# A macaron layer on one core: three phases instead of mixed units, combine weights broadcast by DMA, scores taken twice

## The diff under test

The units are no longer mixed with attention: all four first feed-forward units run as one software pipeline of 36 chunks, then attention as a pipeline of 16 groups of 128 queries (four per sequence), then the second four units. `TIMELINE` lists the slots, and tables say in which slot each step of layer norm, routing and projection stands.

- A chunk passes gate, up, SiLU (one table function, no Tanh), product with up, product with the combine weight (six chunks of nine on GpSimd, two on VectorE, none for the shared one), high part (ScalarE), remainder (GpSimd) and down, spread over six slots, in a ring of eight buffers. All down products are now three float32r ones.
- The combine weights go to DRAM transposed and come back by one DMA per chunk that broadcasts each expert's row to 64 partitions.
- The scores are taken twice. The first has queries on partitions, 32 queries against 96 keys of four heads each per quarter, with the mask as extra rows of the product; only its row maximum is used. The maxima are transposed on VectorE and written by DMA as two rows (high part, remainder) of the queries. The second has keys on partitions, with mask and maximum as rows of the contraction, so that the exponential gives the probabilities as the product with the values wants them.
- Queries and keys go through DRAM to be laid out in the partitions; query and key parts are no longer made by repeated projections.

The core of the diff:

```diff
-            with eng.Fori(3, 5) as u:
+HID_LAG, HI_LAG, LO_LAG, DOWN_LAG = 3, 4, 5, 6
+def timeline():
+    order = [(FFN1, s) for s in range(PASS)]
+    late = [(FFN1, s) for s in range(PASS, SLOTS)]
+    for t in range(NG + 3):
+        order.append((ATTN, t))
+        order += late[2 * t:2 * t + 2]
+    order += [(FFN2, 0), (ATTN, NG + 3)]
+    order += [(FFN2, s) for s in range(1, SLOTS)]
+    return order
...
-                    pe.matmul(c_bank(attn, e)[:], sel[:, e, :], comb_t[:], start=True, stop=True).then_inc(c_psum, 1)
+            def combine_weights(r):
+                sp.wait_ge(comb_t_done, r + 1)
+                sp.dma_start(comb_dram[r % 2], comb_t[:]).then_inc(comb_stored, 16)
+                sp.wait_ge(comb_stored, 16 * (r + 1))
+                for e in range(NP2):
+                    if r > 0:
+                        wait_hid(sp, CH * (r - 1) + e)
+                    sp.dma_start(c_all[:, e], comb_dram[r % 2, 2 * e:2 * e + 2].unsqueeze(1)
+                                 .to_broadcast([2, M, SEQ])).then_inc(c_in[e], 16)
...
-                    act.activation(th[:, e % 2], g_bank(u, attn, e)[:], ACT.Tanh, scale=0.5).then_inc(tanh_done, 1)
+                act.activation(ring[:, n % RING], pG[:, n % 2], ACT.Silu).then_inc(silu_done, 1)
+                dve.tensor_tensor(ring[:, n % RING], ring[:, n % RING], pU[:, n % 2], ALU.mult).then_inc(gu_done, 1)
+                pool.tensor_tensor(ring[:, n % RING], ring[:, n % RING], c_all[:, n % CH], ALU.mult)\
+                    .then_inc(hid_pool, 1)
+                act.activation(hid_hi[:, n % HILO], ring[:, n % RING], ACT.Copy).then_inc(hi_done, 1)
+                pool.tensor_tensor(hid_lo[:, n % HILO], ring[:, n % RING], hid_hi[:, n % HILO].bitcast(F32),
+                                   ALU.subtract).then_inc(lo_done, 1)
...
-                    pe.matmul(bank[:], ident_bf[:], mask[:, mask_kind(i):mask_kind(i) + 1, :]
-                              .to_broadcast([P, 4, P]), start=True, stop=False)
-                    pe.matmul(bank[:], q_rep[:, h, i, :, :].rearrange("p c q -> p (c q)"),
-                              k_diag[:, :, ks:ks + P], start=False, stop=True).then_inc(s_psum, 1)
-                        ins = pe.transpose(pT[:, P * s:P * (s + 1)], prob[:, i % 2, 4 * h + s, :], ident[:])
+                    ins = pe.matmul(pG[:, b, 0:4 * W32], q_rep[:, g // 2, i % (B32 // 2)].rearrange("p c q -> p (c q)"),
+                                    k_diag[:, g // 2, i % (B32 // 2)].rearrange("p j k -> p (j k)"),
+                                    start=True, stop=True)
+                pe.matmul(pU[:, i % 2], k_t[:, 2 * g + b], q_t[:, n % 2, 8 * heads:8 * heads + 8, 64 * b:64 * (b + 1)],
+                          start=True, stop=True).then_inc(st_psum, 1)
+                act.activation(probs[:, n % 2, i], pU[:, i % 2], ACT.Exp).then_inc(exp_done, 1)
...
+            def max_rows(n):
+                pool.wait_ge(m_t_done, n + 1)
+                wait(pool, st_psum, 4 * (n - 1))
+                for part in range(2):
+                    pool.dma_start(q_t[KQ - 2 + part:KQ - 1 + part, n % 2].bitcast(F32)
+                                   .rearrange("p h t -> p (h t)").rearrange("p (r q) -> p r q", q=32),
+                                   max_t[part:P:2, n % 2]).then_inc(m_in[n % 2], 16)
...
+                dve.tensor_reduce(neg_max[:, :, 2 * h:2 * h + 2].rearrange("p j b -> p b j"),
+                                  pG[:, :, 0:4 * W32].rearrange("p b (j k) -> p b j k", j=4), AX.X, ALU.max,
+                                  negate=True).then_inc(max_done, 1)
...
+            for slot in TIMELINE:
+                kind, t = slot
+                if kind == ATTN and t < NG:
+                    scores(t, 0)
+                if kind == ATTN and 0 <= t - 4 < NG:
+                    output_to_rows(t - 4)
+                if kind == ATTN and 0 <= t - 2 < NG:
+                    key_scores(t - 2, 0)
+                    key_scores(t - 2, 1)
+                if kind == ATTN and t < NG:
+                    scores(t, 1)
...
+                if kind == ATTN and 0 <= t - 3 < NG:
+                    weighted_values(t - 3)
```

More of the change, by code:

```diff
@@ L34 @@
 UNITS = 2 * NB
[L35 to L57, removed]
@@ new lines, with on_dve, pool_hids, dve_hids @@
+Q_SPREAD = {(FFN1, 32): (0, 0), (FFN1, 34): (0, 1), (ATTN, 3): (1, 0), (ATTN, 4): (1, 1), (ATTN, 7): (2, 0),
+            (ATTN, 8): (2, 1), (ATTN, 11): (3, 0), (ATTN, 12): (3, 1)}
+PROJECT = {(ATTN, 7): 0, (ATTN, 11): 1, (ATTN, 15): 2, (ATTN, 19): 3}
+DVE_HID = (2, 6)
+def on_dve(n):
+    return n % CH in DVE_HID
+def pool_hids(n):
+    return sum(1 for m in range(n + 1) if m % CH < NP2 and not on_dve(m))
+def dve_hids(n):
+    return sum(1 for m in range(n + 1) if on_dve(m))
+FIRST_DELAY = (3, 2, 2, 1, 1)
@@ new lines, in chunks, with slot, windows, macaron @@
+def chunks(kind, s, lag):
+    if kind == ATTN:
+        return []
+    first = PASS if kind == FFN2 else 0
+    def slot(n):
+        return n - first + lag + (FIRST_DELAY[n] if lag and n < len(FIRST_DELAY) else 0)
+    return [n for n in range(first, first + PASS) if slot(n) == s]
+def windows(row, start, count, step, width):
+    return bass.AP(tensor=row.tensor, offset=row.offset + start, ap=[list(row.ap[0]), [step, count], [1, width]])
+def macaron(nc, x, wg, wu, wd, gk, gbias, wq, wkv, wf, bias_in, ones_in, ident_in, tri_in, mask32_in, qrows_in,
+            krows_in, out):
@@ L216, in macaron @@
[L216 to L228, removed]
@@ L309, in _ @@
[L309 to L316 removed]
+            sp.dma_start(gk_raw[:], gk).then_inc(gk_in, 16)
@@ new lines, in _ @@
+            for i in range(3):
+                sp.dma_start(third(wd_raw, i), third(wd, i)).then_inc(wd_in[i], 16)
+            def combine_weights(r):
[7 more added lines that the diff above has]
+                                 .to_broadcast([2, M, SEQ])).then_inc(c_in[e], 16)
@@ new lines, in load_k_diag, with load_q_stage @@
+            def load_k_diag(a, h):
+                sp.wait_ge(k_stored, 48 * (a + 1))
+                if a > 0:
+                    sp.wait_ge(s_psum, 2 * (G4 * (a - 1) + 2 * h + 2))
+                for j in range(4):
+                    sp.dma_start(k_diag[PARTS * j:PARTS * (j + 1), h, :, j, :].bitcast(F32),
+                                 windows(k_dram[a % 2], 32 * h * B32 // 2, B32 // 2, 32, W32))\
+                        .then_inc(k_diag_in[h], 16)
+            def load_q_stage(a):
+                sp.wait_ge(q_stored, 48 * (a + 1))
+                wait(sp, q_rep_done, 2 * a)
+                rows = q_dram[a % 2].rearrange("(c j) r t -> j r c t", j=4)
+                for j in range(4):
+                    sp.dma_start(q_stage[PARTS * j:PARTS * (j + 1)].bitcast(F32), rows[j]).then_inc(q_stage_in, 16)
@@ new lines, in _ @@
+            for h in range(2):
+                rows = k_diag[4 * PARTS:P, h].bitcast(F32).rearrange("p b j k -> p (b j) k")
+                edge = slice(0, 4) if h == 0 else slice(4 * (B32 // 2 - 1), 4 * B32 // 2)
+                inner = slice(4, 4 * B32 // 2) if h == 0 else slice(0, 4 * (B32 // 2 - 1))
+                sp.dma_start(rows[:, edge], mask32_dram[:, 2 * h:2 * h + 1].to_broadcast([32, 4, W32]))\
+                    .then_inc(rows_in, 16)
+                sp.dma_start(rows[:, inner], mask32_dram[:, 1:2].to_broadcast([32, 4 * (B32 // 2 - 1), W32]))\
+                    .then_inc(rows_in, 16)
@@ new lines, in _ @@
+            sp.wait_ge(pads_in, 16)
+            store_q(0)
+            store_k(0)
+            combine_weights(3)
+            load_k_diag(0, 0)
+            load_q_stage(0)
+            load_k_t(0, 0)
+            load_q_t(0)
+            load_k_t(0, 1)
+            load_q_t(1)
+            load_k_diag(0, 1)
+            load_k_t(0, 2)
+            load_k_t(0, 3)
+            for t in range(NG):
+                a, g = divmod(t, G4)
+                nxt = a + 1 < NB
+                if g == 0 and nxt:
+                    store_q(a + 1)
+                if g == 1 and nxt:
+                    store_k(a + 1)
+                if g == 2 and nxt:
+                    load_k_diag(a + 1, 0)
+                    load_q_stage(a + 1)
+                if g == 0 and a > 0:
+                    load_k_diag(a, 1)
+                if t > 1:
+                    load_q_t(t)
+                if g == 2 and nxt:
+                    load_k_t(a + 1, 0)
+                if g == 3 and nxt:
+                    load_k_t(a + 1, 1)
+                if g == 0 and a > 0:
+                    load_k_t(a, 2)
+                if g == 1 and a > 0:
+                    load_k_t(a, 3)
@@ new lines, in _ @@
+            pool.wait_ge(w_hi_done, 7)
+            pool.tensor_tensor(third(wd_lo, 0), third(wd_raw, 0), third(wd_hi, 0).bitcast(F32), ALU.subtract)\
+                .then_inc(w_lo_pool, 1)
+            for slot in TIMELINE:
+                kind, t = slot
+                if slot in X_STATS:
+                    rstd_of(X_STATS[slot])
```

(247 more changed lines are left out.)

1398 lines of the change are left out of this document (557 added, 841 removed).

## The computation

```python
def ffn(x):                                   # 16 routed experts of width 64, one shared expert of 128
    scores = sigmoid(x @ gate_kernel)         # choice: scores + gate_bias, 2 of 4 groups, then 4 experts
    combine = 2.5 * w / (sum(w) + 1e-20)      # w: chosen scores at the 4 chosen experts, 0 elsewhere
    inter = silu(x @ w_gate[e]) * (x @ w_up[e])
    y = sum_e combine[:, e] * (inter @ w_down[e])
    return y + (silu(x @ sw_gate) * (x @ sw_up)) @ sw_down
def attn(x):                                  # 16 query heads of 8, one key and one value head
    logits = (q @ k.T) / sqrt(8)              # kept where |query - key| <= 32, else -1e30
    return softmax(logits) @ v @ Wf.T + bf
x = x + 0.5 * ffn(layernorm(x))
x = x + attn(layernorm(x))
x = x + 0.5 * ffn(layernorm(x))
```

## The kernel as it stood

| | before |
|---|---|
| timed runs, median (lowest to highest) | 363.77 us (362.63 to 366.31) |
| profiled execution: time, span | 366.69 us, 364.9 us |
| TensorE busy | 336.8 us (92%) |
| VectorE busy | 278.2 us (76%) |
| ScalarE busy | 236.2 us (65%) |
| GpSimd busy | 172.6 us (47%) |
| chain that ended last, shares | PE 68%, DVE 14%, ACT 10%, issue 6%, POOL 1%, DMA 1% |
| bytes moved by DMA | 5.21 MB |
| mean granted TensorE clock | 0.967 |

### One profiled run, no edit

One profiled execution on the slowest core, in us unless ns is written; L12 is line 12 of the kernel. 1 busy time (PEld: TensorE's weight loads), 2 busy tenths in 40 slices (PEclk: granted clock), 3 DMA queues, 4 the chain that ended last, 5 costly groups with the idle time before them and its releaser, 6 DMA issues.

```text
span 364.9 us, 6327 instructions
## 1 busy us (share of the span) xinstructions
PE 336.8 (92%) x1760; PEld 228.2 (63%) x1760; DVE 278.2 (76%) x757; ACT 236.2 (65%) x626; POOL 172.6 (47%) x171
## 2 busy tenths in 40 slices
PE   6869879799999999999999999999999899996995
PEld 2547557457676567676568766557766557764762
DVE  3876977999869859969958878957967956597552
ACT  2525625345988865888866888866798874541541
POOL 5435375733763343862533872523752425641452
PEclk9869989989999999999999999999999999996999
DMA  7600000000000000000000000000010000100101
GB/s 235 186 1 0 3 0 0 0 4 0 0 2 2 2 0 2 2 2 0 4 0 0 0 0 0 0 0 2 0 31 2 2 0 2 29 2 0 31 0 29
DMA packets 6439, 5.21 MB, mean 14 GB/s; under 512 B 1162, under 2 KB 5900, under 8 KB 6412
## 3 DMA queue, kind: packets, MB, share of 16 engines
q1 hardware_dynamic: 6412, 4.89, 4.3%
HBM read 3.84 MB, written 1.05 MB: 13 GB/s over the span
## 4 chain that ended last, share of the span: by engine, by line
PE 68%; DVE 14%; ACT 10%; issue 6%; POOL 1%; DMA 1%; DVEq 0%; ACTq 0%; POOLq 0%
PE pT L1070 7%; PE pO L1080 4%; PE pY L964 4%; ACT prob L492 4%; PE pA L1038 4%; PE pS L1113 3%; PE pU L925 3%; PE pS L1111 3%; PE pU L926 3%; PE pU L927 3%; PE pG L925 3%; PE pG L926 3%; PE pS L925 3%; PE pG L927 3%; PE pS L926 2%
## 5 line engine op out<-in xcount | busy, mean ns | idle before, releaser
L393 POOL TENSOR_TENSOR hid_hi<-hid,one 128x512 fp32r<-128x512 f32 x36 | 37.6, 1044 | 90.1 <-DVE hid L806 85.7
L492 ACT ACTIVATE prob<-pS,neg_max 128x128 f32<-128x128 f32 x256 | 73.2, 377 | 5.4 <-DVE neg_max L812 4.7
L384 POOL TENSOR_TENSOR hid<-gu,c_sb 128x512 f32<-128x512 f32 x32 | 41.1, 1286 | 45.2 <-ACT c_sb L543 29.1
L812 DVE TENSOR_REDUCE neg_max<-pS 128x4 f32<-128x512 f32 x64 | 43.8, 684 | 9.2 <-PE pS L1113 8.9
L473 ACT ACTIVATE th<-pG 128x512 f32<-128x512 f32 x54 | 32.6, 603 | 27.6 <-PE pG L927 26.9
L782 DVE SCALAR_TENSOR_TENSOR sg<-th,pG 128x512 f32<-128x512 f32 x54 | 36.5, 677 | 16.4 <-ACT th L473 16.2
L396 POOL TENSOR_TENSOR hid_lo<-hid,hid_hi 128x512 fp32r<-128x512 f32 x36 | 46.3, 1285 | 2.8
L484 ACT ACTIVATE prob_t<-pT 128x512 f32<-128x512 f32 x64 | 38.9, 607 | 11.8 <-PE pT L1070 11.8
L1070 PE MATMUL pT<-ident,prob 128*128 128x128 f32 x256 | 38.9, 275 | 5.4 <-ACT prob_t L484 5.4
L964 PE MATMUL pY<-hid,wd_sb 128*128 128x512 f32 x72 | 37.8, 620 | 0.4 <-POOL hid L384 0.4
L1113 PE MATMUL pS<-k_diag,q_rep 128*128 128x512 f32 x64 | 37.3, 582 | 0.0
(11 more groups left out here) (217 smaller groups left out, 791.1 us busy)
## 6 DMA issues: line engine op xcount, KB each, us to landing
X<-x SPq DMA_DIRECT2D x4, 256.0 KB, 7.2
out<-X SPq DMA_DIRECT2D x3, 256.0 KB, 2.3
wg_raw<-wg SPq DMA_DIRECT2D x1, 576.0 KB, 3.9
wu_raw<-wu SPq DMA_DIRECT2D x1, 576.0 KB, 4.8
wd_sb<-wd SPq DMA_DIRECT2D x1, 576.0 KB, 6.7
sel_raw<-sel_in SPq DMA_DIRECT2D x1, 512.0 KB, 5.6
out<-X SPq DMA_DIRECT2D x2, 128.0 KB, 1.9
mask_raw<-mask_in SPq DMA_DIRECT2D x1, 192.0 KB
```

The source lines that it names most:

```text
L384: pool.tensor_tensor(hid[:, e % HIDS, :], gu[:, e % 2, :], c_sb[:, e % 2, :], ALU.mult)\
L393: pool.tensor_tensor(hid_hi[:, e % HIDS, :], hid[:, e % HIDS, :], one[:].to_broadcast([P, SEQ]), ALU.mult).then_inc(hid_hi_done, 1)
L492: ins = act.activation(prob[:, i % 2, s, :], (pS0, pS1)[h][:, P * (s % 4):P * (s % 4 + 1)], ACT.Exp, bias=neg_max[:, s:s + 1])
L812: dve.tensor_reduce(neg_max[:, 4 * h:4 * h + 4], (pS0, pS1)[h][:].rearrange("p (s k) -> p s k", s=4), AX.X, ALU.max, negate=True).then_inc ...
```

## Expected

The prediction took TensorE as the bound before; afterwards GpSimd paces feed-forward and VectorE attention. Feed-forward 176 + attention 75 + filling 10 + start 16 + drain 12 = 289 us, range 268 to 320.

## Timing with the edit

The edit cost 59.7% of the run time.

| | before | after |
|---|---|---|
| timed runs, median (lowest to highest) | 363.17 us (361.72 to 366.64), 10 runs | 580.73 us (579.09 to 583.88), 10 runs |
| ratio to before | 1 | 1.597 (95% interval 1.591 to 1.603) |
| span of the profiled execution | 364.9 us | 578.4 us |
| TensorE, VectorE, ScalarE, GpSimd busy | 336.8, 278.2, 236.2, 172.6 us | 332.1, 195.7, 194.8, 210.5 us |
| bytes moved by DMA | 5.21 MB | 37.02 MB |

The account below looks back on a forecast made before the run.

Parts of the forecast that it names:

- the pace of a feed-forward unit: Feed-forward, nine chunks a unit: GpSimd sets the pace at 22 us, TensorE needs somewhat less; eight units take 176 us.
- GpSimd's fifteen operations: Feed-forward unit: six products with the combine weight and nine remainders on GpSimd, 15 x 1.286 = 19.3 us.
- the rival: New DRAM round trips, about 2 us a landing, not hidden: attention 176 us, kernel about 390 us; chance of slower 0.06.
- 16 + 88 = 104 us: Start of the kernel, 16 us, plus the first four of eight feed-forward units, which together were given 176 us.
- 75 + 10 = 85 us: Attention: 16 groups paced by VectorE, 75 us, plus perhaps 10 us for filling the pipeline.
- 88 + 12 = 100 us: Last four of eight feed-forward units, which together were given 176 us, plus 12 us for the last unit's drain.
- 4.7 us a group: Attention on VectorE: two maxima over 768 elements, 2.0 us, plus an estimated 2.7 us for remainders, normalization and small operations.
- the products that TensorE loses and gains: TensorE loses probability transposes (38.9 us), mask product (24.8) and combine-weight selection (22.7); it gains 64 score products with keys on partitions.

## Looking back

### Why the prediction was wrong

**The main cause.** The kernel became slower because each load of combine weights, 256 KB broadcast from two DRAM rows to 128 partitions, kept only two of the 16 DMA engines busy: 5.0 us a load at 51 GB/s and a DMA share of 0.13, eight loads a unit, 40 us a unit. With every load issued as two, each with 64 rows as its outermost dimension, and the bytes and rows unchanged, the kernel took 399.6 us instead of 580.7 us: 181 of the 217.6 us that it had lost. Reading 128 different rows in the old shape left it at 581.3 us, so the shape of the transfer decides, not the repeated reading; nor is it the size, since a 256 KB load of input with 128 rows outermost landed after 2.8 us. The Trainium skill, page "DMA: Bandwidth & Descriptors", section "Why a DMA increments its semaphore by 16 and not by 1", says that the number of engines is the largest one up to 16 that divides the outermost dimension (the first that is longer than one) of both sides; the trace agrees: 0.13 times 16 is two engines for an outermost dimension of 2.

**The step that failed.** The prediction was 289 us, with a range of 268 to 320 us. It set the pace of a feed-forward unit by GpSimd's fifteen operations and 3 us of normalization, 22 us, and had no term for the weights' loads; their price stood only in the rival, as a latency of about 2 us a landing that the slots might not hide. The operation's own time was right (1.27 and 1.28 us against 1.286 us), but GpSimd stood idle for 216.1 us waiting for weights. From the diff alone 2 MB a unit were to be seen. In the shape with 64 rows outermost the 2 MB of a unit were issued in 10.1 us, and in the second feed-forward phase they were hidden: outputs stood 31.1 and 22.6 us apart with these loads, and 31.0 and 22.6 us apart in a run that loads the weights for the first unit alone. So the step that failed is the missing term for the loads: at the rate of the shape that was written they take 40 us a unit, and 22 us can't hide them.

**The stated way to the other side.** The prediction's main rival named the round trips through DRAM, and the weights among them, but priced the wrong ones: an attention group at 11 us instead of 4.7, by several landings of about 2 us in a chain. Measured, the 16 groups' maxima took 98.5 us, 6.2 us each, and attention is no slower with the slow loads than with the split ones. Where the rival was right, that a round trip isn't hidden, what fails to hide is not a latency but eight transfers of 5.0 us.

**The pieces of the sum.** The columns give the prediction, the changed kernel, and that kernel with each load of weights split in two; the lines run to the first score maximum, from there to the first gate product of the second feed-forward phase, and from there to the end:

| | predicted | after | loads split |
|---|---|---|---|
| start and first feed-forward phase | 16 + 88 = 104 us | 270 us | 152 us |
| attention | 75 + 10 = 85 us | 120 us | 120 us |
| second feed-forward phase and drain | 88 + 12 = 100 us | 188 us | 126 us |

The loads explain 118 us of the first line and 62 us of the third. With the split the sum is still exceeded by 109 us (its 16, 10 and 12 us for start, filling and drain came from no row, and no run measured them apart):

- Attention was sized by VectorE, 4.7 us a group. In the stretch of the 16 groups TensorE has more to do (the changed kernel by windows: busy us and instructions of TensorE, its weight loads, VectorE, ScalarE, GpSimd; clock, DMA share, GB/s):

```profile
270.00:369.00 99.00, 78.04 (x527) 47.69 (x525) 62.69 (x170) 52.29 (x104) 40.79 (x59) 0.93 0.40 99
```

TensorE is busy for 78.0 of 99 us, 4.9 us a group, and VectorE for 62.7, 3.9 us a group, less than the 4.7 us that it was given; TensorE's products are the largest part of the chain within this stretch, about half of it. The prediction named the products that TensorE loses and gains without working out what remains there in this phase alone. Why a group takes 6.2 us when no engine is busy that long, no run shows.
- Most feed-forward units don't reach GpSimd's pace of 22 us even with split loads: outputs stood 33.9, 23.2 and 32.8 us apart in the first phase, 31.1 and 22.6 us in the second. Leaving out the routing of three units, on top of the split, took 14.0 us off (385.6 instead of 399.6 us), 4.7 us a unit; sparing them the change of ScalarE's table took 2.0 us off, within the spread of the runs. The prediction gave routing no place in the unit at all, and it counted each engine's operations as if the other engines left them alone. With the loads split, VectorE's routing steps take 74.1 us instead of 56.0 us: a step of 0.22 us took about 1.2 us when it began during one of GpSimd's wide operations, and ended right behind it. How much of the 14.0 us is due to that, no run shows.
- The stretch before the first output is long: with the split it was copied at 78.4 us, before the change at 55.1 us. GpSimd waited 14.5 us there for the first weights, which need the whole chain from layer norm over routing to the store and the load.

**What was right.** The work taken off the engines is gone: VectorE and ScalarE are busy for 82 and 41 us less than before the change (with split loads 62 and 45 us), and with split loads TensorE is busy for 295.4 us instead of 336.8. In the changed kernel TensorE's busy time stayed at 332.1 us although it has less to do, because its granted clock fell with the waiting: from 85.0 to 87.5 us, behind a long wait, the granted clock was 0.50 and the chain gives 0.43 us to a float32r product of 512 columns; from 88.5 us on it was 1.00, and such a product takes 0.23 us.

**What stays open.** With the loads split the kernel is still 36 us slower than before. The routing of three units accounts for 14.0 us; these runs don't divide the rest among attention, the other units' routing and the first unit. Nor was a better place for the routing steps tried, or one that keeps them clear of GpSimd's wide operations.

### What to carry to other kernels

A DMA's shape is part of its price. Where an access pattern begins with a small dimension, such as two rows broadcast to 64 partitions each, look at the DMA share during that transfer: 0.13 is two engines of 16. Issue one transfer per row instead, so that the 64 copies are outermost: that is what was measured here, and another order of dimensions within a single transfer was not. And when a change moves work from an engine to a queue, give the queue its own line in the sum, bytes by the rate of that very shape, and compare it with the pace of the unit that has to hide it. Once the wait is gone, look again at the engines that it had kept apart.

### What the runs showed that was not expected

- The slow loads stretch transfers issued close behind them on the queue: a store of 32 KB from 1.6 to 11.8 us, a load of 256 KB of input to 16.4 us (3.8 us behind split loads).
- Two transfers of 128 KB cost SyncE's queue 1.2 us, one of 256 KB with an outermost dimension of two 5.0 us. The first two slow loads were issued in 0.65 and 0.49 us, the third in 2.9 us and the next four in 5.0 to 5.1 us: from there on issuing goes at the pace of the transfers, and the queue is blocked for everything else.
- With all engines waiting the granted clock stood at 0.50, the lower of TensorE's two levels (1.2 GHz); over the kernel it averaged 0.793, over the one with split loads 0.892.
- A VectorE step of 128x64 takes 0.22 us by itself and about 1.2 us when one of GpSimd's 128x512 operations is under way as it begins: all seven such cases among two kinds of routing steps with split loads end 0.08 to 0.09 us behind GpSimd's operation, and the nine others are short. The kernel before shows it too, with five such cases of 0.9 to 1.3 us.
